# Layer probabilities summed on VectorE by groups of heads, tile 0's power ahead of the rotary tables, other filler matmuls, own banks for tile 1's first gate and factor blocks

## The chip, the cores and the metric

One Trainium2 chip, eight NeuronCores on two dies of four. Every core runs the same program on its own 256-row window of the sequence, and no core waits for another. The metric is the device time in microseconds of the slowest core. The kernel before took 128.81 us, the median of three runs (128.46 to 132.99).

## The reference

A cross-attention block and two layers of a local-attention block, all fp32:

- x (1024 x 128) is normalised and is the query of an attention over 6404 context rows; keys and values are projections of the same context. Width 128, one head. The result, projected, is added to x.
- Then, on the normalised sum y, two layers. Each shifts half of the features down by one token, projects to q, k and v (8 heads of 64), l2-normalises q and k, scales them by a learned vector, rotates them (rotary with xpos scale) and attends inside windows of 64 tokens that also see the window before; the heads' results are projected by `wo` and added. Then shift, layer norm, `h @ w1 + b1` split into a factor `a` and a gate `g` of 341 columns each, `a * gelu(g)`, `@ w2 + b2`, added.
- The two layers' result is added to the sum after the cross attention. That sum is the output.

In each layer the softmax is `prob = exp(score - max)`, divided by its sum over the keys.

## The kernel before

**Tiling.** A core holds 256 rows as two tiles of 128 (t = 0, 1). It owns the last 124 (core 0: 156) of them; the rows above are there because each layer looks one window back. Layer l needs from tile 0 only the last 64 rows (l = 0) or the last 32 (l = 1), `Q_FROM`. For tile 0 the heads stand beside each other, so that a tile 0 step has 4 heads' width in layer 0 and 2 in layer 1, group g = 2. Tile 1 works in two groups of 4 heads, g = 0 and 1.

**Cross attention (steps `c_...`).** The 51 key tiles come in 7 chunks (index c) for each query tile j. `c_score` is 8 matmuls into two banks, `c_keep` copies them out (ScalarE), `c_max` folds maxima (VectorE), `c_sub` and `c_exp` make probabilities, `c_weigh` multiplies by the values, and `c_uturn`, `c_ucopy`, `c_out`, `c_merge`, `c_pow` and `c_norm` finish a tile: transpose, copy, output projection, merge into x, the power -1/2 of the variance on GpSimd, normalise. `c_pow(j)` is the only step of the five last that GpSimd carries.

**The rotary tables.** GpSimd multiplies the rotary tables by the learned scales (`scale_table`, L1118 to L1125) once the DMA of tables and scales has landed (`ld_g`). This stands in program order ahead of every step of the list on GpSimd, so ahead of `c_pow(0)`.

**The order.** `AT` holds one number for each step, layer (or query tile) and tile; `ORDER` sorts the steps by it, and each engine runs its steps in that order (`run`). Only the sequence counts at run time. The waits are explicit semaphores. Each engine is a queue in order: a step that waits holds all behind it.

**Fillers.** `keep_busy` issues matmuls of a zeroed 128 x 128 tile that nothing reads, to keep TensorE occupied. `BUSY_FIRST` gives three counts in the preamble (before the Wq Wk product, before `make_q(0)`, before the first `c_score`), `BUSY_AT` gives counts ahead of steps. One fp32 matmul shows as two records. There are 13 + 23 = 36 fillers, 72 records.

**The layers.** `turn_y` (transpose), `proj_q/k/v`, `move_k` and `square_k` (ScalarE), `cos_k`, `add_k`, `scale_k`, `cos_q`, `sin_q`, `add_q` (VectorE), `sin_k` and the powers (GpSimd), `turn_q/k`, `scores`, `max` (VectorE), `exp` (`probs`, L1020: one ACTIVATE a head with `accum_out`, the sum of the row), `rz` (L1379, reciprocal of the sums), `turn_p` and `own` (transpose of the probabilities and its copy), `turn_z` and `copy_z` (transpose of the reciprocals and its copy), `weigh`, `norm_o`, `proj_o`, `add_o` (L1395). Then `shift`, `stats`, `pow_f`, `norm_f`, `turn_f`, `copy_f`, `gate` and `up` (L866: three blocks of up to 128 hidden columns each, gate in bank 2 and up in bank 0 of the tile), `gelu` (L1063), `mid` (L1416), `feed` (L879), `add_f` (L1424 in layer 0; L1426 and L1428 in layer 1: one add to y1, one to x), and the store (L521).

Of the kernel before, what the change touches and what calls it, by code (L numbers as in the profile page):

```python
# [67 lines left out]
    square_k2=((57.42,), (86.21,),),
    square_q=((59.37, 63.00,), (87.54, 90.29,),),
    cos_k2=((57.35,), (87.32,),),  # L70
    sin_k2=((57.35,), (86.34,),),
    sum_k2=((59.07,), (86.97,),),
    pow_k2=((59.82,), (87.44,),),
    add_k2=((60.11,), (87.91,),),
    scale_k2=((61.66,), (88.72,),),
    cos_q2=((60.92,), (89.05,),),
    sin_q2=((61.26,), (88.24,),),
    add_q2=((62.26,), (89.37,),),
    sum_q2=((63.28,), (88.51,),),
    pow_q2=((64.54,), (90.59,),),  # L80
    turn_q2=((63.31,), (90.07,),),
    turn_k2=((62.78,), (90.28,),),
    copy_q2=((64.02,), (90.79,),),
    copy_k2=((63.53,), (90.97,),),
    scores2=((64.44,), (91.38,),),
    max2=((65.86,), (92.30,),),
    exp2=((66.81,), (92.93,),),
    turn_p2=((68.77,), (93.87,),),
    own2=((69.54,), (94.82,),),
    rz2=((68.90,), (95.48,),),  # L90
    weigh2=((70.35,), (96.37,),),
    turn_z2=((69.32,), (95.91,),),
    copy_z2=((70.26,), (96.59,),),
    norm_o2=((71.20,), (97.00,),),
    proj_o2=((71.78,), (97.58,),),
    add_o=((73.04, 79.24,), (98.70, 105.09,),),
    shift=((73.46, 79.76,), (99.40, 105.51,),),
    stats=((74.04, 80.74,), (100.97, 106.49,),),
    pow_f=((74.78, 81.48,), (101.71, 107.23,),),
    norm_f=((77.50, 82.13,), (103.36, 107.88,),),  # L100
    turn_f=((77.90, 82.54,), (103.76, 108.28,),),
    copy_f=((78.23, 82.92,), (104.06, 108.67,),),
    gate=((79.02, 83.36,), (107.01, 109.11,),),
    up=((80.52, 84.10,), (106.27, 109.85,),),
    gelu=((79.98, 84.32,), (107.97, 110.07,),),
    mid=((81.48, 85.06,), (108.27, 110.81,),),
    feed=((81.80, 85.71,), (110.59, 111.33,),),
    add_f=((82.76, 86.67,), (111.63, 112.29,),),
    move_k0=((None, 62.42,), (None, 89.42,),),
    square_k0=((None, 62.13,), (None, 89.99,),),  # L110
    cos_k0=((None, 62.95,), (None, 89.83,),),
    sin_k0=((None, 62.83,), (None, 89.83,),),
    sum_k0=((None, 62.59,), (None, 90.50,),),
    pow_k0=((None, 63.59,), (None, 91.39,),),
    add_k0=((None, 64.04,), (None, 90.86,),),
    scale_k0=((None, 65.39,), (None, 93.06,),),
    cos_q0=((None, 64.37,), (None, 91.19,),),
    sin_q0=((None, 63.64,), (None, 91.52,),),
# [97 lines left out]
def xattn_ffn_kernel(nc, x, ctx_keys, ctx_1024, Wk, Wv, bv, Wq, bq, Wo, bo,  # L216
# [91 lines left out]
    with ExitStack() as ctx:  # L308
# [769 lines left out]
        def _(pool):  # L1078
# [402 lines left out]
```

## Time and profile before

| | |
|---|---|
| median of 3 runs | 128.81 us |
| the profiled execution's own time | 128.58 us |
| its span, slowest core (core 5) | 126.7 us |
| spans of the eight cores | 120.3 to 126.7 us |
| core 5 busy: PE, DVE, ACT, POOL | 117.0, 77.7, 66.8, 34.1 us |
| mean granted clock, core 5; others | 0.945; 0.984 to 1.000 |

The profiled execution took 1.88 us more than the span of its slowest core. PE is TensorE, DVE VectorE, ACT ScalarE, POOL GpSimd, SP the queue that issues transfers. Busy time of PE contains the fillers. A granted clock of 1.00 is 2.4 GHz, 0.50 is 1.2 GHz; it is given by core, and can be read for each stretch of a core.

### The profile page before, as it was taken

To read this page: it belongs to the slowest core of one execution; us is meant where nothing else is said; L and a number is where in the kernel's file an instruction comes from. 1 tells how busy PE (TensorE), PEld (TensorE's weight loads), DVE (VectorE), ACT (ScalarE), POOL (GpSimd) and SP (SyncE) were. 2 spreads that over 40 slices of the span, in tenths; PEclk is the share of its full clock that TensorE was granted. 3 is DMA by queue.
4 is the path that set the end of the run, shared out by engine and by line. 5 is a ranking of instruction groups with operands and counts; after the bars stand their busy time and mean duration, and the time that the engine had idled before them with its cause. 6 is when DMAs were issued, how large, how long until landed. Compare 5 with 4: busy or idle time off the path is not lost.

```text
span 126.7 us, 2636 instructions; the slowest of 8 cores (120.3 to 126.7 us)
## 1 busy us (share of the span) xinstructions
PE 117.0 (92%) x970; PEld 98.6 (78%) x970; DVE 77.7 (61%) x188; ACT 66.8 (53%) x154; POOL 34.1 (27%) x70
## 2 busy tenths in 40 slices
PE   6999999999999799999968999898997899989891
PEld 6899999899999799998545667796643567779771
DVE  2400047799999989671699985436499943442232
ACT  4213465545894266650617698941568744845320
POOL 1340000000002009600567981101259950010100
PEclk9999999999999999999999999999999655799869
DMA  2889999899875369331000000000000000000000
GB/s 74 156 211 297 318 315 246 239 269 286 258 180 72 73 154 298 68 46 13 8 0 0 0 0 3 5 0 0 5 3 0 0 0 5 0 0 5 0 0 26
DMA packets 16487, 11.51 MB, mean 91 GB/s; under 512 B 5193, under 2 KB 15066, under 8 KB 16474
## 3 DMA queue, kind: packets, MB, share of 16 engines
q1 hardware_dynamic: 16328, 11.27, 34.3%
q8 instruction: 8, 0.13, 0.5%
q10 hardware_dynamic: 146, 0.07, 0.2%
q14 instruction: 5, 0.04, 0.1%
HBM read 11.25 MB, written 0.08 MB: 89 GB/s over the span
## 4 chain that ended last, share of the span: by engine, by line
PE 57%; DVE 24%; issue 12%; ACT 3%; POOL 1%; POOLq 0%; DVEq 0%; ACTq 0%
PE psum L669 12%; PE psum L635 10%; DVE top L1233 7%; PE psum L592 6%; PE psum L866 4%; PE psum L835 3%; PE psum L879 3%; DVE lane L1238 3%; DVE near L1248 3%; PE psum L784 2%; PE psum L774 2%; PE psum L823 2%; PE psum L716 2%; PE psum L757 2%; ACT near L1020 1%
## 5 line engine op out<-in xcount | busy, mean ns | idle before, releaser
L635 PE MATMUL psum<-q_sb,near 128*128 128x128 f32 x204 | 24.6, 278 | 0.1
L635 PEld LDWEIGHTS psum<-q_sb,near 128*128 128x128 f32 x204 | 23.8, 194 | 0.5 <-ACT near L942 0.3
L592 PE MATMUL psum<-idle 128*128 128x128 f32 x72 | 14.9, 347 | 1.0 <-DVE idle L1189 1.0
L592 PEld LDWEIGHTS psum<-idle 128*128 128x128 f32 x72 | 12.5, 247 | 2.4 <-issue 1.4
L669 PE MATMUL psum<-far,near 128*128 128x129 f32 x102 | 12.1, 275 | 0.0
L669 PE MATMUL psum<-far 128*128 128x129 f32 x102 | 11.9, 275 | 0.0
L669 PEld LDWEIGHTS psum<-far 128*128 128x128 f32 x102 | 11.7, 192 | 0.0
L669 PEld LDWEIGHTS psum<-far,near 128*128 128x128 f32 x102 | 11.7, 192 | 0.0
L701 PE MATMUL psum<-wqkv_sb,hT 128*128 128x512 f32 (+1 forms) x18 | 9.1, 611 | 0.2 <-DVE hT L1285 0.2
L1113 POOL CAST mask_r<-mask 128x320 fp32r<-128x320 f32 x1 | 0.4, 449 | 32.1 <-DMA before_sb<-in_before_dram 32.1
L949 ACT ACTIVATE near<-near 128x1024 f32<-128x1024 f32 (+1 forms) x7 | 6.7, 980 | 4.5 <-DVE near L1248 4.5
L942 ACT COPY far<-psum 128x1024 f32<-128x1024 f32 x6 | 6.1, 1011 | 5.1 <-PE psum L635 5.1
L1151 POOL TENSOR_TENSOR far<-far,minus_half 128x4 f32<-128x4 f32 x8 | 8.6, 1079 | 0.5 <-DVE far L1299 0.5
L1020 ACT ACTIVATE prob<-psum,far 128x128 f32<-128x128 f32 x16 | 7.1, 459 | 2.3 <-DVE far L1371 2.3
L942 ACT COPY near<-psum 128x1024 f32<-128x1024 f32 x6 | 6.1, 1014 | 3.9 <-PE psum L635 3.9
L1248 DVE TENSOR_TENSOR far<-far,psum 128x1024 f32<-128x1024 f32 (+1 forms) x7 | 7.6, 1120 | 0.7 <-PE psum L656 0.6
L1233 DVE TENSOR_TENSOR top<-near 128x1024 f32<-128x1024 f32 x1 | 1.2, 1226 | 10.4 <-ACT near L942 10.4
L1248 DVE TENSOR_TENSOR near<-near,psum 128x1024 f32<-128x1024 f32 (+1 forms) x7 | 7.5, 1118 | 0.0
L949 ACT ACTIVATE far<-far 128x1024 f32<-128x1024 f32 (+1 forms) x7 | 6.5, 976 | 1.3 <-DVE far L1248 1.3
L1233 DVE TENSOR_TENSOR top<-top,near 128x1024 f32<-128x1024 f32 (+1 forms) x5 | 5.5, 1091 | 2.2 <-ACT near L942 2.2
L1140 POOL TENSOR_TENSOR near<-near,rotl 128x256 f32<-128x256 f32 (+1 forms) x4 | 2.7, 703 | 11.4 <-ACT near L977 11.4
L1233 DVE TENSOR_TENSOR top<-top,far 128x1024 f32<-128x1024 f32 (+1 forms) x5 | 5.4, 1087 | 0.2
(194 smaller groups left out, 224.5 us busy)
## 6 DMA issues: line engine op xcount, KB each, us to landing
far<-in_ctx_dram SPq DMA_DIRECT2D x5, 640.0 KB, 9.9
near<-in_ctx_keys_dram SPq DMA_DIRECT2D x5, 512.0 KB, 10.7
wqkv_sb<-in_L_ffn_wqkv_dram SPq DMA_DIRECT2D x1, 1536.0 KB, 10.8
w_sb<-in_L_ffn_w_dram SPq DMA_DIRECT2D x1, 682.0 KB
near<-in_ctx_keys_dram SPq DMA_DIRECT2D x2, 256.0 KB, 5.2
wo_sb<-in_L_ffn_wo_dram SPq DMA_DIRECT2D x1, 512.0 KB, 7.3
rotl<-in_rot_tab_dram SPq DMA_DIRECT2D x2, 128.0 KB, 3.7
w_sb<-in_L_ffn_w_dram SPq DMA_DIRECT2D x4, 64.0 KB
```

The costliest lines, as they stand in the source:

```text
L592: pe.matmul(into[:, 0:P], idle[:, :], idle[:, :], start=True, stop=True)
L635: m = pe.matmul(psum[:, 2 * (i % 2) + s // 4, s % 4 * P:(s % 4 + 1) * P], keyT[:, tile * P:(tile + 1) * P], q_sb[:, j * P:(j + 1) * P], st ...
L669: m = pe.matmul(psum[:, 6 + j, 0:D + 1], S[j][:, tile * P:(tile + 1) * P], vals[:, tile, 0:D + 1], start=tile == 0, stop=tile == KT)
L701: m = pe.matmul(proj_bank(t, i)[r, :], hT[l][:, t * P + r.start:(t + 1) * P], wqkv_sb[:, l, i * INNER:(i + 1) * INNER], start=True, stop=True)
L835: m = pe.matmul(out_bank(t)[r, 0:D], oT[t][:, c, r], wo_sb[:, l, c, :], start=c == 0, stop=c == H // 2 - 1)
L866: m = pe.matmul(bank(t, 2 * kind)[0:w, b * P:b * P + n], w1_sb[:, l, kind * HID + c0:kind * HID + c0 + w], h2T[t][:, 0:n], start=True, sto ...
L942: act.copy(S[j][:, cols_of(c)].rearrange("p (a b) -> p a b", a=2), psum[:, 2 * (i % 2):2 * (i % 2) + 2, 0:n // 2 * P]).then_inc(kept, 1)
L949: act.activation(S[j][:, cols_of(c)], S[j][:, cols_of(c)], ACT.Exp, scale=SCALE).then_inc(prob_ready, 1)
L1020: m = act.activation(prob[t][:, hd, P - w:P], score_bank(g, e % 2)[:, (e // 2) * w:(e // 2 + 1) * w], ACT.Exp, bias=nb[t][:, hd:hd + 1], s ...
L1151: m = pool.tensor_tensor(rinv[t][:, k, hs], ss[t][:, k, hs], minus_half[:, hs], ALU.pow)
L1233: dve.tensor_tensor(top[:, j, 0:n], S[j][:, cols_of(0)] if c == 1 else top[:, j, 0:n], S[j][:, cols], ALU.max).then_inc(topped, 1)
L1248: dve.tensor_tensor(s, s, psum[:, 4 + j, P:2 * P].unsqueeze(1).broadcast_to([P, len(chunks[c]), P]), ALU.subtract).then_inc(lowered, 1)
```

## The change

- `probs` loses `accum_out`. The step `rz` gains a `tensor_reduce` over the keys of the group's heads (VectorE, 4 heads x 128, for tile 0 of layer 1 2 heads x 64), with a wait for it, ahead of the reciprocal.
- The scaling of the rotary tables moves into `c_pow(0)`, behind its power, and goes k before q in each layer; `sin_k`, `cos_k`, `cos_q` and `sin_q` wait for the table they read instead of for all four.
- The two adds at the end of layer 1 are parted: x + y1 is made in `add_o`, and the last step is a single add of the feed's bank.
- Tile 1's gate block 0 and factor block 0 get banks of their own and are made first (gate 0, factor 0, gate 1, 2, factor 1, 2), with two increments of the semaphores each, so that `gelu` and `mid` of block 0 start on them alone.
- `BUSY_FIRST` goes from [7, 2, 4] to [7, 0, 2], and `BUSY_AT` from 23 fillers in 14 places to 42 in 21: 51 fillers where there were 36.
- `AT` is another order. Around the merge: `turn_y(0, 0)` stood ahead of `c_weigh(1, 5)` and now stands behind the last `c_weigh`; `proj_k(0, 0)` stood ahead of `c_uturn(1)` and now `proj_q(0, 0)` and then `proj_k(0, 0)` stand behind `c_out(1)`, so that tile 1's merge is ahead of tile 0's `cos_k2` on VectorE. In layer 0 `turn_z2` and `copy_z2` follow `weigh2`, and `rz0` stands ahead of `max1`. In layer 1 `proj_v(1, 1)` stands ahead of `turn_k2` and `scores2`.

```diff
-    turn_y=((51.22, 60.23,), (83.18, 87.32,),),
+    turn_y=((55.49, 59.70,), (83.21, 87.36,),),
...
-BUSY_AT = {("w_turn", 0, 0): 1, ("turn_y", 0, 1): 5, ("proj_k", 0, 1): 2, ("scores2", 0, 0): 2, ("turn_q1", 0, 1): 1,
-    ("turn_p1", 0, 1): 1, ("feed", 0, 0): 1, ("turn_y", 1, 0): 1, ("scores2", 1, 0): 2, ("turn_p0", 1, 1): 1,
-    ("turn_p1", 1, 1): 1, ("shift", 1, 1): 2, ("turn_f", 1, 1): 1, ("gate", 1, 1): 2}
-BUSY_FIRST = [7, 2, 4]
+BUSY_AT = {("w_turn", 0, 0): 1, ("c_uturn", 1, 0): 1, ("c_out", 1, 0): 1, ("turn_y", 0, 1): 6, ("proj_k", 0, 1): 3,
+    ("scores2", 0, 0): 4, ("scores0", 0, 1): 2, ("turn_k1", 0, 1): 1, ("turn_p1", 0, 1): 3, ("turn_f", 0, 0): 2,
+    ("feed", 0, 0): 1, ("turn_y", 1, 0): 1, ("gate", 0, 1): 2, ("scores2", 1, 0): 1, ("turn_q0", 1, 1): 2,
+    ("turn_k0", 1, 1): 1, ("scores0", 1, 1): 1, ("turn_z0", 1, 1): 1, ("shift", 1, 1): 2, ("turn_f", 1, 1): 3,
+    ("gate", 1, 1): 3}
+BUSY_FIRST = [7, 0, 2]
...
+        def hidden_bank(t, kind, b):
+            if t == 0:
+                return bank(t, 2 * kind)[:, b * P:(b + 1) * P]
+            if b == 0:
+                return bank(t, 1 + kind)[:, 0:P]
+            return bank(t, 3 * kind)[:, (b - 1) * P:b * P]
...
+            def gate(l, t):
...
+                    hidden(1, l, t, 0).then_inc(gate_pe[t], 1)
+                    hidden(0, l, t, 0).then_inc(up_pe[t], 1)
+                    for b in range(1, NBLK):
+                        m = hidden(1, l, t, b)
+                    m.then_inc(gate_pe[t], 1)
...
-                                           ACT.Exp, bias=nb[t][:, hd:hd + 1], scale=rinv[t][:, 0, hd:hd + 1],
-                                           accum_out=z[t][:, hd:hd + 1])
+                                           ACT.Exp, bias=nb[t][:, hd:hd + 1], scale=rinv[t][:, 0, hd:hd + 1])
...
             def c_pow(j, b):
                 powers(NT + j, slice(j, j + 1))
+                if j == 0:
+
+                    pool.wait_ge(ld_g, 16 * G_LOADS)
+                    link(pool.tensor_scalar(sc_b[:, 0, :, :], sc_b[:, 0, :, :], QK_SCALE, None, ALU.mult))
+                    for l in range(DEPTH):
+                        for k in (1, 0):
+                            scale_table(l, k)
...
                     dve.wait_ge(p_ready[g], nth(f"exp{g}", l, t))
+                    link(dve.tensor_reduce(z[t][:, hs], prob[t][:, hs, P - n_keys(l, t):P], AX_X, ALU.add))
                     dve.reciprocal(rz[t][:, hs], z[t][:, hs]).then_inc(rz_ready[g], 1)
...
+                if l + 1 == DEPTH:
+
+                    dve.tensor_tensor(x_sb[r, t, :], x_sb[r, t, :], y1[l][r, t, :], ALU.add).then_inc(x_part, 1)
...
-                    dve.tensor_tensor(last[t][r, :], bank(t, 1)[r, 0:D], y1[l][r, t, :], ALU.add).then_inc(y_ready, 1)
-                    dve.wait_ge(y_ready, i)
-                    dve.tensor_tensor(x_sb[r, t, :], x_sb[r, t, :], last[t][r, :], ALU.add).then_inc(x_out, 1)
+                    dve.wait_ge(x_part, t + 1)
+                    dve.tensor_tensor(x_sb[r, t, :], bank(t, 1)[r, 0:D], x_sb[r, t, :], ALU.add).then_inc(x_out, 1)
```

## Rows read from the trace of the kernel before

**Rows 1.** The view of the cores: span, mean granted clock.

```profile
core 2: 123.6 us, clock 0.984
core 3: 120.6 us, clock 1.000
core 5: 126.7 us, clock 0.945
```

**Rows 2.** Busy time by stretch, core 5: stretch, engines, PEclk, DMA share, GB/s.

```profile
104.00:106.00 2.00, 2.00 (x30) 1.71 (x30) 0.29 (x1) 1.85 (x9) 0.00 (x0) 0.50 0.04 8
...
120.00:122.00 2.00, 2.00 (x10) 1.71 (x10) 0.04 (x1) 0.87 (x3) 0.00 (x0) 0.50 0.00 0
```

**Rows 3.** Timeline, core 5, VectorE: start us, us, instruction, what it waited for.

```profile
91.23 0.29 DVE L1424 TENSOR_TENSOR y<-psum,yatt 128x128 f32<-128x128 f32 x1 [0.58 <-PE psum L879]
...
114.90 0.29 DVE L1395 TENSOR_TENSOR yatt<-psum,y 128x128 f32<-128x128 f32 x1 [0.97 <-PE psum L835]
...
124.42 0.29 DVE L1428 TENSOR_TENSOR x_sb<-x_sb,far 128x128 f32<-128x128 f32 x1
```

**Rows 4.** Timeline, core 3, VectorE: the same three instructions.

```profile
90.91 0.29 DVE L1424 TENSOR_TENSOR y<-psum,yatt 128x128 f32<-128x128 f32 x1 [0.58 <-PE psum L879]
...
110.41 0.29 DVE L1395 TENSOR_TENSOR yatt<-psum,y 128x128 f32<-128x128 f32 x1 [0.97 <-PE psum L835]
...
118.32 0.29 DVE L1428 TENSOR_TENSOR x_sb<-x_sb,far 128x128 f32<-128x128 f32 x1
```

**Rows 5.** Timeline, core 5, 5 to 10 us, TensorE and ScalarE.

```profile
5.43 0.27 ACT L912 COPY qT<-psum 128x128 f32<-128x128 f32 x1
5.84 1.23 PE L592 MATMUL psum<-idle 128*128 128x128 f32 x4
...
7.57 2.06 PE L592 MATMUL psum<-idle 128*128 128x128 f32 x8
...
7.94 0.37 ACT L916 ACTIVATE q_sb<-psum,pre 128x128 f32<-128x128 f32 x1
...
9.42 0.63 PE L635 MATMUL psum<-q_sb,near 128*128 128x128 f32 x2
```

**Rows 6.** Timeline, core 4: key tile 4 at the start of the scores.

```profile
8.84 0.71 PE L635 MATMUL psum<-q_sb,near 128*128 128x128 f32 x4 [0.37 <-DMA near<-in_ctx_keys_dram]
```

**Rows 7.** Waits, core 2, 50 to 62 us: total, times, longest.

```profile
DVE y L1205 <- POOL rstd L1089: 1.9, 1, 1.9
```

**Rows 8.** Timeline, core 2, GpSimd: the tables' first instruction, and the power behind them.

```profile
50.20 0.55 POOL L1116 TENSOR_SCALAR sc_b<-sc_b 128x128 f32<-128x128 f32 x1 [9.00 <-DMA sc_b<-in_L_ffn_k_scale_dram]
...
54.72 0.57 POOL L1089 TENSOR_TENSOR rstd<-rstd,minus_half 128x1 f32<-128x1 f32 x1
```

**Rows 9.** Timeline, core 1, around tile 1's merge.

```profile
61.35 1.25 DVE L1291 TENSOR_TENSOR near<-near,rotl 128x512 f32<-128x512 f32 x1 [1.05 <-ACT near L977]
...
61.47 0.49 PE L680 MATMUL psum<-wvb,uT 128*128 128x128 f32 x2 [0.15 <-ACT uT L953]
```

**Rows 10.** Busy time by stretch, core 3, layer 0's attention.

```profile
67.00:73.00 6.00, 5.45 (x57) 3.74 (x56) 5.93 (x20) 4.27 (x15) 5.73 (x9) 1.00 0.00 0
```

**Rows 11.** Timeline, core 1, ScalarE: two heads' exponentials.

```profile
71.74 0.46 ACT L1020 ACTIVATE near<-psum,near 128x128 f32<-128x128 f32 x1 [0.17 <-DVE near L1371]
72.10 0.19 ACT L1020 ACTIVATION_READ_ACCUMULATOR near<-psum,near 128x1 f32 x1
72.19 0.45 ACT L1020 ACTIVATE near<-psum,near 128x128 f32<-128x128 f32 x1
```

**Rows 12.** Timeline, core 7, VectorE: a reduction of 512 columns out of SBUF.

```profile
61.13 0.68 DVE L1299 TENSOR_REDUCE near<-near 128x8 f32<-128x512 f32 x1
```

**Rows 13.** Timeline, core 7, TensorE: five fillers at full clock.

```profile
60.27 1.28 PE L592 MATMUL psum<-idle 128*128 128x128 f32 x10
```

**Rows 14.** Timeline, core 3: tile 1's gelu and product in layer 1.

```profile
115.69 0.88 ACT L1063 ACTIVATE far<-psum,b1c 128x128 f32<-128x128 f32 x3 [1.08 <-PE psum L866]
...
116.36 0.86 DVE L1416 SCALAR_TENSOR_TENSOR mid<-psum,b1c,far 128x128 f32<-128x128 f32 x3 [2.22 <-PE psum L866]
```

More of the change, by code:

```diff
@@ L68 @@
[L68 to L118, printed above, removed]
@@ new lines @@
+    proj_v=((59.84, 62.78,), (87.50, 90.63,),),
+    move_v=((60.93, 67.46,), (88.59, 94.72,),),
+    move_k2=((59.00,), (86.25,),),
+    square_k2=((59.50,), (85.97,),),
+    square_q=((58.13, 62.67,), (87.58, 90.60,),),
+    cos_k2=((59.63,), (87.04,),),
+    sin_k2=((59.63,), (86.67,),),
+    sum_k2=((60.45,), (86.38,),),
+    pow_k2=((61.20,), (87.43,),),
+    add_k2=((61.42,), (88.16,),),
+    scale_k2=((63.04,), (88.61,),),
+    cos_q2=((61.08,), (89.21,),),
+    sin_q2=((58.90,), (88.94,),),
@@ new lines @@
+    copy_z2=((72.40,), (97.13,),),
+    norm_o2=((72.81,), (97.52,),),
+    proj_o2=((73.53,), (97.86,),),
+    add_o=((74.65, 79.25,), (98.98, 105.19,),),
+    shift=((75.82, 79.79,), (99.40, 105.61,),),
+    stats=((76.40, 80.77,), (101.13, 106.59,),),
+    pow_f=((77.14, 81.51,), (101.87, 107.33,),),
+    norm_f=((77.79, 82.16,), (102.84, 107.98,),),
+    turn_f=((78.34, 82.57,), (104.27, 108.38,),),
+    copy_f=((78.67, 82.96,), (104.58, 108.76,),),
+    gate=((79.05, 83.40,), (106.37, 109.20,),),
@@ new lines @@
+    up=((80.55, 84.14,), (107.11, 109.94,),),
+    gelu=((80.32, 84.36,), (107.33, 110.16,),),
+    mid=((81.51, 85.10,), (108.26, 110.90,),),
+    feed=((81.83, 85.75,), (110.68, 111.42,),),
+    add_f=((82.79, 86.74,), (111.72, 112.38,),),
+    move_k0=((None, 62.08,), (None, 89.46,),),
+    square_k0=((None, 61.80,), (None, 90.03,),),
+    cos_k0=((None, 62.70,), (None, 89.87,),),
+    sin_k0=((None, 62.85,), (None, 89.87,),),
+    sum_k0=((None, 62.35,), (None, 90.56,),),
+    pow_k0=((None, 63.61,), (None, 91.49,),),
@@ new lines @@
+    own0=((None, 72.86,), (None, 100.17,),),
+    rz0=((None, 71.95,), (None, 99.28,),),
+    weigh0=((None, 74.43,), (None, 101.32,),),
+    turn_z0=((None, 72.90,), (None, 100.24,),),
+    copy_z0=((None, 76.56,), (None, 102.07,),),
+    norm_o0=((None, 77.02,), (None, 102.48,),),
+    scores1=((None, 70.04,), (None, 96.91,),),
+    max1=((None, 73.17,), (None, 98.11,),),
+    exp1=((None, 74.12,), (None, 99.06,),),
+    turn_p1=((None, 75.36,), (None, 100.86,),),
+    own1=((None, 76.04,), (None, 101.54,),),
@@ L407, in xattn_ffn_kernel @@
         frs = [carve(t, 1) for t in range(NT)]
-        last = [carve(t, D) for t in range(NT)]
         h2T = [carve(t, P) for t in range(NT)]
@@ L453, in xattn_ffn_kernel @@
         hn_pe, h2T_ready = sem("hn_pe"), sem("h2T_ready")
-        gate_pe, up_pe, gelu_ready, mid_ready = sem("gate_pe"), sem("up_pe"), sem("gelu_ready"), sem("mid_ready")
+        gelu_ready, mid_ready = sem("gelu_ready"), sem("mid_ready")
+        gate_pe, up_pe = ([sem(f"{s}_pe{t}") for t in range(NT)] for s in ("gate", "up"))
         w2_pe, y_ready = sem("w2_pe"), sem("y_ready")
@@ L902, in _ @@
                      proj_o0=proj_o(0), proj_o1=proj_o(1), proj_o2=proj_o(2),
-                     shift=shift, turn_f=turn_f, gate=hidden(1, gate_pe), up=hidden(0, up_pe), feed=feed), keep_busy_for)
+                     shift=shift, turn_f=turn_f, gate=gate, up=up, feed=feed), keep_busy_for)
         @block.scalar
```

210 lines of the change are left out of this document (110 added, 100 removed).

## The prediction

> **What bounds the kernel now.** I read the cores first. They run the same program, and only core 5 is long: 126.7 us, where core 3 takes 120.6 and core 2 123.6 [rows 1]. Its mean granted clock is the lowest. Then the stretches: core 5's TensorE was granted 0.50, the lower level of 1.2 GHz, in the middle of layer 1 and again in the tail, 1.00 between [rows 2]. Then the timeline, for what this costs. From layer 0's last add to layer 1's `add_o` core 5 takes 114.90 - 91.23 = 23.67 us [rows 3], core 3 at full clock 110.41 - 90.91 = 19.50 [rows 4]: the fall in layer 1 costs **4.17 us**. From there to the last add it is 9.52 against 7.91: the fall in the tail costs **1.61 us**. So the time is that of the one core whose clock fell in layer 1; TensorE at full clock is not a bound there, as before the fall it had waited for VectorE, which is busy 5.93 of 6.00 us in layer 0's attention and about as dense at the head of layer 1 [rows 10]. The first phase (scores and weighing of the context) is TensorE's own work, so that whatever moves its start moves all behind it.
>
> The sum is made on this execution, 128.58 us = core 5's span of 126.7 + 1.88. The median of the runs is 0.23 higher.
>
> **The change, part by part, on core 5.**
>
> 1. *Preamble fillers, 2 + 2 fewer.* `make_q(0)` could start at 5.70, when its input is copied, and stands behind two fillers; the scores' query is ready at 8.31, and four fillers run from 7.57 to 9.63, the first score at 9.42 [rows 5]. Two more fillers cost (2.06 - 1.23) / 2 = 0.42 each, so the scores start 4 x 0.42 = 1.7 us earlier. TensorE is then still at 1.2 GHz (0.42 a filler; 1.28 / 5 = 0.26 at most at full clock [rows 13]), so until the clock rises 1.7 us of work gets done that is worth half: **-0.9**. Ends: -1.7, and +0.7 if the thinner preamble lets the clock rise later, with the first chunk's 8 matmuls still at the lower level (8 x 0.2 = 1.6 lost). I take the middle, since the gap that opens is filled with real matmuls. On a core that is at full clock by then nothing is won: key tile 4 is not there before 8.84 [rows 6].
>
> 2. *Tile 0's power ahead of the tables.* On core 2 VectorE waited 1.9 us for it [rows 7], because the tables' scales had landed at 50.20 and the power came behind them at 54.72 [rows 8]; 0.57 of that is the power itself. It gives core 2 about 1.2 us, core 5 nothing (0). What is queued behind the tables now is `sin_k` and tile 1's power: the tables take 54.72 - 50.20 = 4.5 us and need to be done when the first `cos_k2` starts, 61.35 in [rows 9]. They have 2 us to spare. With that cover gone each us late would be a us.
>
> 3. *Tile 1's merge ahead of tile 0's `cos_k2`.* The output product starts at 61.47 and is done at 61.96, and VectorE is in `cos_k2` from 61.35 until 62.60 [rows 9]: the merge is 0.6 us late by that, and some 0.5 more by the projection of k and its copy, which go ahead of the transposes. That is -1.1, but `cos_k2`'s 1.25 us and all of tile 0's head now come into the stretch where VectorE has no gap [rows 10]. **0**; ends -1.1 and +1.25.
>
> 4. *Sums on VectorE.* A head's ACTIVATE starts 0.45 after the last one; the reading of the accumulator starts 0.36 after its ACTIVATE and is what the next one waits for [rows 11]. Without it the spacing is 0.36 and the last reading goes too: 3 x 0.09 + 0.1 = 0.35 for four heads. The reduction of 4 x 128 columns costs 0.68 [rows 12] plus some 0.1 for its wait. The reciprocals now come about 0.4 later and the probabilities 0.35 earlier, the transposes of the probabilities and their copy cover most of that, and `weigh` starts about when it did. Of the five reductions one in layer 0 stands ahead of `max1` in the stretch without a gap: +0.78, less 0.35: **+0.4**. Ends: -0.7 (both exponentials of the chain, all sums hidden) and +2.8 (4 x 0.78 + 0.35 - 0.7). The Trainium skill, ScalarE: Activation LUTs, section "What ACT_TABLE_LOAD costs", has an ACTIVATE with an immediate scale and bias at 186 ns + 0.833 ns a column, 93 ns more for each pointer operand, and back-to-back ones overlapping by 93: 386 ns spacing here, an estimate, 0.26 won for four heads in place of 0.35, and the sum 0.1 higher. The row's 0.46 for one is near its 479.
>
> 5. *19 more fillers behind the preamble.* One costs at most 0.26 [rows 13]. Each stands ahead of a matmul group that waits for another engine, as the gaps of TensorE in the stretch of [rows 10] allow (5.45 busy of 6.00 with pipelined ends counted). Hidden but for a few: **+0.3**. Ends: 0 and 19 x 0.26 = 4.9.
>
> 6. *The tail.* One add of 0.29 and its link go: 0.33. `mid`'s three products start together at 116.36 when all of `up` is there, 0.67 after gelu starts [rows 14]; block 0 now goes ahead, and the last product waits for gelu only: 0.26. One more filler ahead of `gate`: 0.1 back. **-0.5**. Ends -0.6 and +0.2. The early add of x in `add_o` (0.29) runs while VectorE waits for the shift. The narrower table waits cost nothing.
>
> Sum of 1 to 6: -0.9 + 0 + 0 + 0.4 + 0.3 - 0.5 = **-0.7**.
>
> 7. *The clock.* In layer 1 five fillers stand where proj_v and three were, two more ahead of the gates of tile 0, and the tail goes from five fillers to eight. The fall of core 5 came after the thinnest stretch of layer 1's head; that is where five fillers now stand one by one between short products. I take it that this fall goes on every core and the tail's does not everywhere: **-4.17**. The order of the tail is hardly denser: its fillers go where TensorE waits 0.4 to 0.5 us.
>
> Forecast: 128.58 - 4.17 - 0.7 = 123.7; the median stands 0.2 above: **123.9 us**. Core 2, next in line, ends up beside it: 123.6 - 1.2 - 0.7 = 121.7 of span, 123.6 of time.
>
> **The rivals.**
>
> A. *The fall in layer 1 stays on one core of eight.* For: the head of layer 1 is still VectorE's, the fillers are few and proj_v leaves the place it filled; all runs shown are near 128.5 or above, so with eight cores it was met each time. Against: where the fall began there are now short products with a filler ahead of each, and they hold off nothing that was ready. Time: 128.8 - 0.7 = 128.1, no difference; where that core's tail stays at full clock, 126.5. The Trainium skill, TensorE: Matmul & The Clock Gate, section "What's actually happening", says that the activity counter is free-running and does not restart with the kernel. By that rule the same program falls in one place on one core and elsewhere on the next; the trace agrees, with 23.67 us on core 5 and 19.50 on core 3 for the same instructions.
>
> B. *Both falls go on all cores.* Then 1.61 more: 122.3.
>
> C. *Slower: fillers in the way.* At the lower clock a filler takes 0.42, and those in front of a product that is ready delay it. If the fall stays on one core (A), it runs some ten of the added fillers at 0.42, and nine others at 0.26: up to 6.5 us. It decides against the change from (0.7 + 2.6) / 0.42 = 8 exposed ones. With ten exposed: 128.1 + 4.2 = 132.3. Against: the fillers stood in waits of the order they replace, and PE's own gaps were short.
>
> D. *The sums cost more than they give*, with the fall gone: all reductions exposed, 123.9 + 2.4 = 126.3.
>
> **How the numbers follow.** About 2% is what a measurement of this kernel can tell from no change: 126.2 to 131.4. Forecast 0.48; A 0.24; B 0.12; C 0.07; D 0.09. Faster: 0.48 + 0.12, 0.04 of D, 0.05 of A: 0.69. Same: 0.24 (A and D's rest). Slower: 0.07. The range takes in B and A, low 122.0, high 128.3. The likeliest case's own range, by the ends of 1 to 6 taken together in their nearer halves, is 122.6 to 125.6.
>
> **What would show it.** In the changed kernel's profile: no core granted 0.50 between layer 0's last add and layer 1's `add_o`, and 19.5 us for that stretch on all (A: 23 on one). The first score on slow-clock cores at 7.8 rather than 9.4, the long run of scores 0.9 earlier. VectorE's wait for tile 0's power down to the 0.57 of the power and its hand-over on every core. No reading of an accumulator, ACTIVATEs 0.36 apart, five new reductions of 0.68 (one shorter). From tile 1's merge to layer 0's last add longer by about the 1.1 us that the merge is earlier. 7.4 for the tail at full clock. It is wrong if fillers sit ahead of products whose inputs were ready, if the preamble's clock rises later, or if the fall comes back anywhere in the layers.

## The result

The changed kernel takes **122.86 us** (median of 4 runs, 122.77 to 123.03) against 128.87 for the kernel before (4 runs beside it, 128.46 to 132.99): a ratio of **0.954, 95% interval 0.952 to 0.957**. Forecast were 123.9 us and a range of 122.0 to 128.3. The medians in the table of experiments are over all runs of a kernel; in some runs two or more cores of a die are disturbed at a mean clock under 0.91, and these cores are not counted as fallen there.

The cores of the profiled execution (122.77 us) after; columns as in [rows 1]:

```profile
core 0: 120.9 us, clock 1.000
core 1: 120.6 us, clock 1.000
core 2: 120.5 us, clock 1.000
core 3: 119.7 us, clock 1.000
core 4: 118.9 us, clock 1.000
core 5: 119.5 us, clock 1.000
core 6: 120.9 us, clock 0.984
core 7: 120.4 us, clock 1.000
```

No core is long any more (core 6 has its 0.984 from the preamble). The stages of core 3 after, on VectorE's timeline: tile 0's merge, tile 1's merge, layer 0's last add, layer 1's `add_o` of tile 1 and the sum ahead of time behind it, the last add:

```profile
50.23 0.35 DVE L1293 SCALAR_TENSOR_TENSOR x_sb<-psum,zt,x_sb 128x128 f32<-128x128 f32 x1 [0.51 <-DVE zt L1288]
...
59.11 0.35 DVE L1293 SCALAR_TENSOR_TENSOR x_sb<-psum,zt,x_sb 128x128 f32<-128x128 f32 x1 [0.53 <-PE psum L694]
...
90.88 0.29 DVE L1459 TENSOR_TENSOR y<-psum,yatt 128x128 f32<-128x128 f32 x1
...
109.90 0.29 DVE L1427 TENSOR_TENSOR yatt<-psum,y 128x128 f32<-128x128 f32 x1 [0.87 <-PE psum L849]
110.23 0.29 DVE L1431 TENSOR_TENSOR x_sb<-x_sb,yatt 128x128 f32<-128x128 f32 x1
...
117.42 0.29 DVE L1462 TENSOR_TENSOR x_sb<-psum,x_sb 128x128 f32<-128x128 f32 x1 [0.57 <-PE psum L909]
```

The differences of these starts are the same on all eight cores within 0.03 us. Beside those of before (its core 3 at full clock by [rows 4], core 5 by [rows 3]), in us:

| stretch | before, full clock | before, core 5 | after, every core |
|---|---|---|---|
| start to tile 0's merge, slowest core | 52.4 | 52.2 | 51.4 |
| tile 0's merge to tile 1's | 10.16 | 10.16 | 8.88 |
| tile 1's merge to layer 0's last add | 28.90 | 28.90 | **31.78** |
| to layer 1's `add_o` of tile 1 | 19.50 | **23.67** | 19.02 |
| to the last add | 7.91 | **9.52** | 7.52 |

Of the 5.8 us that the slowest core's span lost, 4.17 and 1.61, together 5.78, are the two falls of the clock, and 0.8 is the start. The stages at full clock, from tile 0's merge to the last add, went from 66.47 to 67.20: **0.7 longer**. The whole gain is clock and start; layer 0 gave back more than the other stages won. Which edit did which is what the experiments ask.

How large the gain is hangs on how often the kernel before falls. Its median was 128.58 us in the seven runs beside e1 to e4, 128.72 in the seven beside e5 to e8 and 127.23 in the seven beside e9 to e12. The three of these 21 runs in which no core's mean clock was under 0.975 took 124.5, 126.0 and 126.5 us.

### The profile page after: what moved, and what is told of

The parts are those of the page before. It is cut to its first block, busy times and chain, and to the rows that moved or that the text cites. A ratio compares the mean times of both kernels' runs of the same rounds, so it can differ in the third digit from the quotient of the medians.

```text
span 120.9 us, 2694 instructions; the slowest of 8 cores (118.9 to 120.9 us)
## 1 busy us (share of the span) xinstructions
PE 114.0 (94%) x1000; PEld 97.4 (81%) x1000; DVE 80.1 (66%) x194; ACT 64.9 (54%) x132; POOL 34.0 (28%) x70
## 4 chain that ended last, share of the span: by engine, by line
PE 60%; DVE 22%; issue 5%; DMA 4%; ACT 4%; POOL 2%; SPq 1%; DVEq 0%; POOLq 0%
PE psum L683 13%; PE psum L649 12%; DVE top L1264 7%; PE psum L606 6%; PE psum L876 5%; DMA near<-in_ctx_keys_dram 4%; DVE lane L1269 3%; DVE near L1279 3%; PE psum L849 3%; PE psum L730 2%; PE psum L715 2%; PE psum L909 2%; PE psum L788 2%; PE psum L837 2%; PE psum L798 2%
## 5 line engine op out<-in xcount | busy, mean ns | idle before, releaser
L649 PE MATMUL psum<-q_sb,near 128*128 128x128 f32 x204 | 25.6, 286 | 0.8 <-DMA near<-in_ctx_keys_dram 0.7
L649 PEld LDWEIGHTS psum<-q_sb,near 128*128 128x128 f32 x204 | 24.8, 201 | 1.2 <-ACT q_sb L946 0.9
L606 PE MATMUL psum<-idle 128*128 128x128 f32 x102 | 17.5, 304 | 1.0 <-DVE idle L1220 1.0
L606 PEld LDWEIGHTS psum<-idle 128*128 128x128 f32 x102 | 15.0, 212 | 3.0 <-issue 1.6
L1118 POOL TENSOR_TENSOR rstd<-rstd,minus_half 128x1 f32<-128x1 f32 x4 | 2.2, 556 | 18.9 <-DVE rstd L1233 18.9
L1050 ACT ACTIVATE prob<-psum,far 128x128 f32<-128x128 f32 x16 | 6.0, 460 | 1.2 <-DVE far L1402 1.2
## 6 DMA issues: line engine op xcount, KB each, us to landing
near<-in_ctx_keys_dram SPq DMA_DIRECT2D x5, 512.0 KB, 10.6
```

The source lines that it names most:

```text
L606: pe.matmul(into[:, 0:P], idle[:, :], idle[:, :], start=True, stop=True)
L649: m = pe.matmul(psum[:, 2 * (i % 2) + s // 4, s % 4 * P:(s % 4 + 1) * P], keyT[:, tile * P:(tile + 1) * P], q_sb[:, j * P:(j + 1) * P], st ...
L1050: m = act.activation(prob[t][:, hd, P - w:P], score_bank(g, e % 2)[:, (e // 2) * w:(e // 2 + 1) * w], ACT.Exp, bias=nb[t][:, hd:hd + 1], s ...
```

## The experiments

Milestones are the instructions named above; "layer 0" is from tile 1's merge to its last add. Times of stages are at full clock, of the profiled execution. "Fell" counts the cores, over all runs, whose mean granted clock lay between 0.91 and 0.975. In the kept profiles that is a fall in layer 1 (0.945 on before's core 5), or one between the merges (0.972 on e7's core 3), or falls in layer 0 and the tail (0.971 on e8's core 1). A fall in the tail alone leaves a core at 0.984 and isn't counted; in the profile of before cores 2, 4 and 7 have it. Before has 42 counted cores of 168 in the 21 runs beside the experiments, in 18 of the 21; 22 of the 42 are at 0.96 or below.

| kernel | median us | between merges | layer 0 | layer 1 | tail | fell |
|---|---|---|---|---|---|---|
| after | 122.86 | 8.88 | 31.78 | 19.02 | 7.52 | 0 of 32 |
| e1 old fillers | 123.05 | 8.87 | 30.98 | 19.30 | 7.52 | 0 of 32 |
| e2 before, new fillers | 126.48 | 10.04 to 14.66 | 29.60 | 19.50 | 7.92 | 1 of 32 |
| e3 ScalarE's sums | 123.20 | 8.87 | 32.31 | 19.00 | 7.52 | 0 of 32 |
| e4 old fillers in layer 0 | 122.13 | 8.88 | 31.11 | 19.02 | 7.52 | 0 of 32 |
| e5 before, new order | 130.73 | 8.71 to 12.01 | 31.83 | 18.87 | 7.91 | 23 of 48 |
| e6 old order and fillers | 128.06 | 9.62 | 30.21 | 20.08 | 7.52 | 12 of 40 |
| e7 tables first | 126.69 | 8.71 to 14.96 | 31.78 | 19.03 | 7.52 | 2 of 40 |
| e8 no fillers | 128.29 | 8.88 | 30.80 | 19.02 | none at full clock | 30 of 32 |
| e9 old fillers, ScalarE's sums | 126.34 | 8.88 | 31.37 | 18.94 | 7.52 | 4 of 40 |
| e10 old preamble | 123.69 | 8.88 | 31.78 | 19.03 | 7.52 | 0 of 32 |
| e11 two last adds | 122.89 | 8.87 | 31.78 | 18.71 | 7.91 | 0 of 32 |
| e12 old order, ScalarE's sums, new fillers late | **121.02** | 9.62 | 28.90 | 19.55 | 7.52 | 0 of 32 |

**e1, the old fillers in the kernel after.**

```diff
-BUSY_AT = { ... 42 fillers at 21 places ... }
+BUSY_AT = { ... the 23 of before ... }
```

> The kernel after with the 23 fillers of before at their old places (the three in the preamble stay at the new places). Theory (the clock is the gain, and the added fillers hold it): on at least one core the granted clock falls again to 1.2 GHz in layer 1 (19.0 us there becomes about 23.7) or in the tail (7.5 becomes about 9.1); layer 0, from tile 1's merge to its last add, loses fillers and is shorter than 31.8 us by at most 2.9; the time is 124 to 127 us. Rival (the new order holds the clock, the fillers only cost): all cores stay at 2.4 GHz, layer 0 is shorter and the time is 120 to 122.5 us.

No core fell in four runs, so the theory that the clock needs the added fillers did not hold in this order. They cost 0.80 in layer 0 and give 0.28 back in layer 1. The time is still not below that of after: the stages are 0.5 shorter (66.67 against 67.20), but core 3 of the profiled execution has its first merge at 52.87, and the four runs go from 122.17 to 123.59.

**e2, the new fillers in the kernel before.** The same exchange the other way round.

> The kernel before with the 42 fillers of after (preamble as before): no other edit. Theory: the falls of the clock in layer 1 and in the tail are gone on all cores; from 128.6 that is -5.8, and the added fillers cost between 0 and 2.9 in layer 0: 123 to 125.7 us. Rival (the clock was held by the new order or the new sums as much as by the fillers): core 5 or another still falls to 1.2 GHz in layer 1, 127 to 129 us.

In the profiled execution no core falls in layer 1 or in the tail. One core in 32, in another run, has a mean clock of 0.973; that run wasn't traced, and it may be a fall between the merges as on e7's core 3 (0.972). So in the old order the new fillers are enough. Layer 0 pays 0.70 for them. The time is above the 123 to 125.7 expected: the start is later (first merge at 53.88 on core 7), and core 1 needed 14.66 us between its merges, see e7.

**e3, ScalarE's sums.**

```diff
-  ACT.Exp, bias=..., scale=...)
+  ACT.Exp, bias=..., scale=..., accum_out=z[t][:, hd:hd + 1])
-  link(dve.tensor_reduce(z[t][:, hs], prob[t][:, hs, ...], AX_X, ALU.add))
```

> The kernel after with the layers' sums of probabilities back on ScalarE (accum_out of the exponentials; no reductions on VectorE); order and fillers stay. Theory A (the reductions are part of what layer 0 lost, 28.90 to 31.78 us): layer 0 is shorter by 0.7 to 2, the time 121 to 122.2 us. Theory B (what ScalarE saves and VectorE adds cancel, and the loss in layer 0 is the fillers'): within 0.4 us of 122.9. Rival C (the sums on VectorE are a gain of their own): 123.5 or more.

Layer 0 is 0.53 longer without VectorE's reductions. In the new order with the new fillers they are a small gain; the time, 0.34 above after, is near theory B.

**e4, layer 0's fillers as before.**

> The kernel after, with the context's and layer 0's fillers as before (12 of them in place of 24); those of layer 1 and of the tail stay new. Theory (the ten added in layer 0 stand in its chain): from tile 1's merge to layer 0's last add 29.5 to 30.5 us in place of 31.8; if the clock then stays at 2.4 GHz in layer 1 the time is about 121.2 us, and if the fillers of layer 0 are what holds it there, one core falls and it is 124 to 126. Rival (the fillers of layer 0 cost nothing, the order costs the 2.9): layer 0 stays at 31.8 and the time at 122.9, or above if the clock falls.

Layer 0 goes to 31.11, short of the 29.5 to 30.5 expected, and the clock stays: 0 of 32 cores fell. So ten of the fillers in layer 0 cost 0.67 and aren't needed for the clock, and the two in the context cost nothing between the merges (8.88 in both). Of the 2.88 that layer 0 lost the ten are a quarter. The two fillers ahead of layer 0's last gate are 0.13 more (31.11 against 30.98 in e1); the order and the sums must be the rest.

**e5, the order alone, in the kernel before** (the table of due times of after, nothing else).

> The kernel before with the new order of the steps alone (its 23 fillers, ScalarE's sums, GpSimd's tables ahead of the power, the old tail and the old preamble stay). Theory (the new order holds the clock in layer 1, as the run with the new order and the old fillers did): no core at 1.2 GHz in layer 1. At 2.4 GHz: 8.9 us between the merges, 31.5 in layer 0 (31.0 and 0.5 for the sums), 19.5 in layer 1, 7.9 in the tail: from core 5's first merge at 52.2 that is 120.0, and 4.2 behind it: 124.2 us, up to 3 more where the tables are late, 1.6 more if the tail's fall stays. Rival (the order needs the new sums, tables or tail with it): a core falls in layer 1, 127 us or more.

The theory did not hold: 23 of 48 cores fell, and the median is 2.0 above that of the kernel before beside it (128.72). So the order does not hold the clock by itself. In the profiled execution three cores fell in layer 1 (21.8 instead of 18.87) and seven in the tail (9.4 to 9.5).

**e6, the order and the fillers of before in the kernel after.**

> The kernel after with the order and the 23 fillers of before; its tables behind tile 0's power, its sums on VectorE, its banks, its last adds and its preamble stay. Theory (order or fillers, one of the two, is needed for the clock): a core falls to 1.2 GHz in layer 1, and its time is 120.9 + 4.2 = 125 us. Rival (the tables, the sums or the tail hold the clock): all cores at 2.4 GHz; the merges 10.2 apart, layer 0 28.4, layer 1 19.2, the tail 7.5, so from the first merge at 51.4 116.7 and 4.2 behind it: 120.9 us, which is faster than after.

Falls as in the kernel before; the tables, sums and banks don't hold the clock either. The only differences to e1 are the order and what follows from it, so with the old fillers it is the order that decides: 0 of 32 cores there, 12 of 40 here. TensorE's stretches of 2 us behind layer 0's last add, first of core 1 here, then of core 3 here, then of core 5 after (stretch, busy, granted clock, DMA share, GB/s):

```profile
94.80:96.80 2.00, 1.45 (x23) 1.00 0.00 0
96.80:98.80 2.00, 1.17 (x5) 0.92 0.00 0
98.80:100.80 2.00, 1.92 (x10) 0.50 0.00 0
```

```profile
94.71:96.71 2.00, 1.45 (x23) 1.00 0.00 0
96.71:98.71 2.00, 1.17 (x5) 1.00 0.00 0
```

```profile
94.70:96.70 2.00, 2.00 (x25) 1.00 0.00 0
96.70:98.70 2.00, 1.81 (x13) 1.00 0.00 0
98.70:100.70 2.00, 2.00 (x29) 1.00 0.00 0
```

On core 1 TensorE goes to 1.2 GHz behind stretches with 1.45 and 1.17 us of work in 2 us each. On core 3 they hold the same and the clock stays, as on cores 4 to 7: the thin stretch is where the clock falls, but it does not say on which core. After, the same two hold 2.00 and 1.81, of which the fillers ahead of `scores0`, `turn_q0` and `turn_k0` are a part. (In e1 they hold 1.81 and 1.14, in e12 1.23 and 1.77, and neither fell.) The loss is 3.7 us in layer 1 (23.80 against 20.08) and 1.6 in the tail (9.12 against 7.52).

And this kernel shows what VectorE's sums cost in the old order. VectorE's timeline, core 3 of e6 (its tile 1's merge is at 60.50), from tile 0's maxima to tile 1's first:

```profile
68.61 0.75 DVE L1396 TENSOR_REDUCE near<-psum 128x2 f32<-128x256 f32 x2
...
71.67 0.68 DVE L1408 TENSOR_REDUCE near<-near 128x4 f32<-128x512 f32 x1
72.38 0.18 DVE L1409 RECIPROCAL near<-near 128x4 f32<-128x4 f32 x1
72.47 0.39 DVE L1328 TENSOR_REDUCE far<-far 128x4 f32<-128x256 f32 x1
72.78 0.41 DVE L1382 SCALAR_TENSOR_TENSOR far<-far 128x256 f32<-128x256 f32 x1
73.11 0.75 DVE L1396 TENSOR_REDUCE far<-psum 128x2 f32<-128x256 f32 x2
```

None of the instructions from 68.61 to 73.11 has a wait: the sum's 0.68 stands whole ahead of tile 1's maxima.

**e7, the tables ahead of tile 0's power again.**

```diff
-  def c_pow(j, b): powers(...); if j == 0: <scale the tables>
+  <scale the tables>
+  def c_pow(j, b): powers(...)
```

> The kernel after with GpSimd's scaling of the tables ahead of tile 0's power again, all else as after. By the prediction's step 2 it costs only where the tables' operands land late: about 1.2 us on such a core, nothing on the others. Theory from the run of before with the new fillers (core 1 needed 14.7 us between its merges in place of 10.2): the wait is up to 4.5 us and falls on another core each time, the time is 124 to 126 us and scatters. Rival (it hides): 122.9 within 0.4.

The wait did not hide, and the median is above the 124 to 126 expected: five of eight cores in the profiled execution took 10.6 us or more between their merges. GpSimd and VectorE, core 3 of e7, then TensorE by stretches of 2 us:

```profile
51.93 0.55 POOL L1156 TENSOR_SCALAR sc_b<-sc_b 128x128 f32<-128x128 f32 x1 [10.24 <-DMA sc_b<-in_L_ffn_k_scale_dram]
...
56.43 0.57 POOL L1118 TENSOR_TENSOR rstd<-rstd,minus_half 128x1 f32<-128x1 f32 x1
```

```profile
57.04 0.35 DVE L1235 TENSOR_SCALAR y<-x_sb,mv,rstd 128x128 f32<-128x128 f32 x1 [4.51 <-POOL rstd L1118]
57.30 1.68 DVE L1278 TENSOR_TENSOR far<-far,psum 128x1024 f32<-128x1024 f32 x2
...
66.41 0.35 DVE L1292 SCALAR_TENSOR_TENSOR x_sb<-psum,zt,x_sb 128x128 f32<-128x128 f32 x1 [0.58 <-PE psum L694]
```

```profile
56.00:58.00 2.00, 0.28 (x3) 1.00 0.26 41
58.00:60.00 2.00, 0.34 (x1) 0.62 0.25 52
60.00:62.00 2.00, 2.00 (x11) 0.50 0.11 1
62.00:64.00 2.00, 2.00 (x11) 0.50 0.01 4
64.00:66.00 2.00, 1.87 (x11) 0.68 0.00 0
```

The chain is longer than the prediction drew it. VectorE stands at `y` for 4.5 us, and behind it in its queue are tile 1's last score subtractions (L1278). Without them ScalarE has no exponentials, TensorE no weighing; it idles from 56.3 to 59.7 and then does the last of the weighing at 1.2 GHz. In after VectorE waits 0.7 us for this power on every core, so 4.5 - 0.7 = 3.8 us of wait become 14.96 - 8.88 = **6.1 us**. The scales were late on other cores in the profiles of before and of e2, so the scatter of the runs (124.4 to 128.9 for the undisturbed) is likely theirs; only one of the five was traced.

**e8, no filler behind the preamble** but that of `w_turn`.

> The kernel after without any filler behind the preamble, but for the one of w_turn (1 in place of 42). Theory (fillers are needed for the clock somewhere, and the 23 of before are enough in the new order): one or more cores fall to 1.2 GHz in a layer, 125 us or more, while layer 0 at 2.4 GHz is 30.0 to 30.8 us. Rival (the new order alone holds it): no fall, 121 to 122 us.

30 of 32 cores fell. In the profiled execution cores 1, 3 and 7 fell in layer 0 (31.7 instead of 30.80) and not in layer 1, core 4 in both, the others in layer 1, and all eight in the tail. Fillers are needed in the new order too; the 23 of before were enough in e1.

**e9, the old fillers and ScalarE's sums in the kernel after** (e1 and e3 together).

> The kernel after with the 23 fillers of before and the sums back on ScalarE. Theory (VectorE's sums are what kept the clock in the run with the new order and the old fillers, since the same order and fillers with ScalarE's sums, the old tables and the old tail fell on three cores): cores fall to 1.2 GHz in layer 1 or in the tail, 125 us or more. Rival (the tables or the tail's banks kept it): no fall; layer 0 31.5 to 31.8 us, layer 1 18.9, the tail 7.5: 123.0 to 123.5 us.

In the profiled execution (122.08 us) no core fell, in three of the five runs one or two did. 4 of 40 cores here and 0 of 32 in e1 are too near each other to say that VectorE's sums make the difference. Why e5, which has also the old tables, tail and preamble, fell so much oftener (23 of 48) isn't settled.

**e10, the preamble's fillers as before.**

```diff
-BUSY_FIRST = [7, 0, 2]
+BUSY_FIRST = [7, 2, 4]
```

> The kernel after with the preamble's nine fillers as before (7, 2 and 4 in place of 7, 0 and 2). By the prediction's step 1 (-0.9, from -1.7 to +0.7): first merges on the slow cores at 51.8 to 52.4 in place of 51.4, and 123.3 to 123.8 us. Rival (the start is set by when the keys and weights land): the same times within 0.3 us of 122.9. Rival (they hold the clock in the preamble): faster, the first scores at 2.4 GHz on every core.

The median is 0.83 above after (0.80 above e11, which ran beside it and takes the time of after). Cores 5 and 6 have their first merge at 52.2, core 7 at 53.7, where the slowest of after has it at 51.4. TensorE's start on core 7 here and on core 2 of after:

```profile
6.28 1.22 PE L606 MATMUL psum<-idle 128*128 128x128 f32 x4
7.29 0.64 PE L615 MATMUL psum<-qT,pre 128*128 128x128 f32 x2
...
8.01 2.05 PE L606 MATMUL psum<-idle 128*128 128x128 f32 x8
9.85 0.64 PE L649 MATMUL psum<-q_sb,near 128*128 128x128 f32 x2
```

```profile
5.59 0.80 PE L615 MATMUL psum<-qT,pre 128*128 128x128 f32 x2
...
6.46 1.20 PE L606 MATMUL psum<-idle 128*128 128x128 f32 x4
7.46 0.63 PE L649 MATMUL psum<-q_sb,near 128*128 128x128 f32 x2
```

**e11, the last add in two again**, the banks stay split.

```diff
-  # add_o: x + y1 ahead of time
-  dve.tensor_tensor(x_sb, x_sb, y1, ADD).then_inc(x_part, 1)
-  dve.tensor_tensor(x_sb, bank(t, 1), x_sb, ADD)
+  dve.tensor_tensor(last, bank(t, 1), y1, ADD);  dve.wait_ge(y_ready, ...)
+  dve.tensor_tensor(x_sb, x_sb, last, ADD)
```

> The kernel after with the last add in two again, one behind the other; the banks stay split. By the prediction's step 6 the tail goes from 7.52 to 7.85 us (+0.33, one more add of that size), and the time to 123.2; the tail of before, 7.91, then leaves 0.06 for the banks and the fillers in place of 0.26 less 0.1. Rival (the adds overlap with the transfer out, or the sum ahead of time costs as much on VectorE): 7.5.

The tail grew as expected, to 7.91, but the time did not: layer 1 is 18.71 in place of 19.02. The rival was right in its second half: the sum ahead of time takes 0.31 in layer 1 and wins 0.39 behind it. The 0.31 fits tile 0's sum (0.29), which stands in VectorE's queue ahead of tile 1's `add_o`. And with the split banks the tail is 7.91, exactly what it is without them (7.91 in before with five fillers in the tail, 7.92 in e2 with eight).

**e12, the old order with ScalarE's sums, the new fillers in layer 1 and the tail only**, and after's tables, tail and preamble.

> The order of before and ScalarE's sums in the kernel after; its tables behind the power, its banks, last adds and preamble stay; the context's and layer 0's fillers are those of before, layer 1's and the tail's are the new ones. Two questions. Theory 1 (the fillers in layer 1 and the tail hold the clock there, wherever the others are): no core falls. Rival: a core falls in layer 1, 125 us or more. Theory 2 (of the 0.8 us that the old order lost with VectorE's sums and the late tables, from the first merge to the end of layer 0, 39.83 against 39.06, the sums are the cause): 39.1 here, then 19.5 and 7.5, from 51.4 117.5, in all 121.7 us, faster than after. Rival (the tables behind the power are the cause): 39.8 here and 122.4 us.

121.02 us (120.87 to 121.19, 4 runs), less than the 121.7 expected. No core fell. That is 1.9 us less than e11, which ran beside it and takes the time of after (122.89), and the stages say nearly the same: 65.59 from tile 0's merge to the last add against 67.20. Against e4, whose fillers are the same, it is 65.59 against 66.53: 0.9 for the order and the sums together. VectorE's first maxima behind tile 1's merge, e12's core 3 and after's:

```profile
59.43 0.35 DVE L1294 SCALAR_TENSOR_TENSOR x_sb<-psum,zt,x_sb 128x128 f32<-128x128 f32 x1
...
67.53 0.75 DVE L1399 TENSOR_REDUCE near<-psum 128x2 f32<-128x256 f32 x2
```

```profile
60.11 0.42 DVE L1330 TENSOR_REDUCE near<-near 128x4 f32<-128x256 f32 x1
60.45 0.48 DVE L1349 TENSOR_TENSOR near<-psum,rotl 128x128 f32<-128x128 f32 x2
...
69.76 0.75 DVE L1398 TENSOR_REDUCE near<-psum 128x2 f32<-128x256 f32 x2
```

From tile 1's merge to tile 0's maxima 8.10 us here, 10.65 after. The maxima are 2.55 later after, and that is most of the 2.88 that layer 0 lost.

## Why the prediction held, and where it did not

The direction, the range and the main cause were right: most of the time came from the fall of the clock in layer 1. The median came out 1.0 below the forecast, 0.6 above rival B's 122.3. That it came so near is partly luck: steps 2 to 6 cost 0.5 more than forecast, and the fall of the tail, forecast to stay, gave 1.6. By the prediction's steps:

1. **Preamble, -0.9.** Right. e10 measures 0.83, and the slow cores' first scores start at 7.5 to 7.9 where 7.8 was forecast and 9.42 stood on core 5 [rows 5].

2. **Tile 0's power, 1.2 on core 2 and 0 on core 5: the step was under-sized.** The sum followed core 5 alone. Which core gets its scales late changes from run to run (cores 0, 2, 4 and 6 in the profile of before, with waits of 1.7 to 3.3 us; 1 and 3 in e2's, 0 and 3 and 5 to 7 in e7's), and the cost is not the wait but the wait and TensorE's fall behind it: up to 6.1 us. With the falls in the layers gone this would have become the bound: e7's undisturbed runs are at 124.4 or more. In after the wait is 0.7 on all eight cores, as the prediction's sign had it. The edit also gives every core of the old order 0.54 between its merges (10.16 to 9.62, e6 and e12). That `sin_k` would stand behind the tables without harm held.

3 and 4. **The order 0 and the sums +0.4: neither is a number of its own.** From tile 0's merge to layer 1's `add_o`, with 12 fillers in layer 0 (e12 has two more, ahead of layer 0's last gate, and the new ones in layer 1):

| | ScalarE's sums | VectorE's sums |
|---|---|---|
| old order | 38.52 + 19.55 = 58.07 (e12) | 39.83 + 20.08 = 59.91 (e6) |
| new order | 40.25 + 18.94 = 59.19 (e9) | 39.85 + 19.30 = 59.15 (e1) |

The two fillers and the new ones of layer 1 don't upset the comparison: before and e2, with the old order and ScalarE's sums, both have 19.50 in layer 1, and before's layer 0 is e12's 28.90.

In the old order the sums cost 1.8, 1.3 in layer 0 and 0.5 in layer 1: one reduction stands in the dense stretch of [rows 10], as step 4 said, and the others aren't hidden in layer 0 or 1, as it had hoped. In the new order they cost nothing (with the new fillers they gain 0.5, e3), but that order costs 1.1 by itself. Step 3 named the price that came: tile 0's head moves out of the time in which VectorE waits for the weighing into the stretch without a gap. VectorE is busy 3.96 us between the merges where it was 5.06, and 23.11 in layer 0 where it was 19.98 (core 3 of each): 3.13 more, and the 1.10 that moved and three reductions of 0.68 are 3.14. Step 3 set against this the merge's own gain at equal size. It gains 0.74 (9.62 to 8.88) and the maxima come 2.1 us later behind it (10.21 in e9 against 8.10). Together the two steps were put at +0.4 and are +1.1 (0.9 with e4's fillers). The prediction's own sign, layer 0 longer by about 1.1 us, came out at 2.88.

The exponentials did come closer. ScalarE's timeline, core 3 of after, four heads, and two heads with their reading in e12:

```profile
70.74 1.50 ACT L1050 ACTIVATE near<-psum,near 128x128 f32<-128x128 f32 x4
```

```profile
72.35 0.46 ACT L1050 ACTIVATE prob<-psum,far 128x128 f32<-128x128 f32 x1
72.70 0.20 ACT L1050 ACTIVATION_READ_ACCUMULATOR prob<-psum,far 128x1 f32 x1
72.80 0.46 ACT L1050 ACTIVATE prob<-psum,far 128x128 f32<-128x128 f32 x1
```

That is (1.50 - 0.46) / 3 = 0.35 from head to head against 0.45, as [rows 11] had it: the prediction's 0.36, and not the 0.386 that it worked out as an estimate from the Trainium skill, ScalarE: Activation LUTs, "What ACT_TABLE_LOAD costs".

5. **The fillers, +0.3: mis-sized, +0.5.** 0.80 in layer 0 less 0.28 in layer 1 (e1), and none in the tail. Ten of them aren't needed for the clock (e4).

6. **The tail, -0.5: wrong.** It is -0.39 in the tail and +0.31 in layer 1, -0.08 in all (e11). The early sum was put at nothing because VectorE waits for the shift; that may be so for tile 1's, but layer 1 lost one such add. The 0.26 of the split banks did not come. Core 3 of after: TensorE's gates and factors, VectorE's two rows of tile 1's products, TensorE's feed; then TensorE's two rows on core 3 of before:

```profile
114.17 1.57 PE L876 MATMUL psum<-far,w_sb 128*128 128x128 f32 x12
...
115.14 0.35 DVE L1451 SCALAR_TENSOR_TENSOR mid<-psum,b1c,far 128x128 f32<-128x128 f32 x1 [1.58 <-ACT far L1092]
115.67 1.71 PE L909 MATMUL psum<-w_sb,mid 128*32 128x128 f32 x12
115.81 0.60 DVE L1451 SCALAR_TENSOR_TENSOR mid<-psum,b1c,far 128x128 f32<-128x128 f32 x2 [0.31 <-PE psum L876]
```

```profile
114.75 1.57 PE L866 MATMUL psum<-far,w_sb 128*128 128x128 f32 x12 [0.26 <-ACT far L1056]
...
116.25 1.71 PE L879 MATMUL psum<-w_sb,mid 128*32 128x128 f32 x12
```

Block 0 goes ahead, but the last two still wait for TensorE's factor products, not for gelu. In [rows 14] all three waited for them. Counted from the gates' start, the last product ends at 2.24 in place of 2.47 us, and that gain is lost: the feed products of both tiles are busy for 1.71 us on end in both kernels and end at 3.21 in both. The step took VectorE's products for the end of the tail, where TensorE's feed was.

7. **The clock, -4.17: right in layer 1, and the tail's fall went too.** That it stays was a guess and is the largest miss: 1.61. The profile of before has it on four cores (2, 4, 5 and 7, 9.52 us each), that of after on none; in the other three runs, without a trace, no span is above 121.2 us. The mechanism was right in half. New fillers are enough: e2 has them in the old order, and e12 has only those of layer 1, of the tail and the two ahead of layer 0's last gate, and fell on none of 32 cores, where e6 fell on 12 of 40 (e6 differs from e12 in the sums too). Whether those at the head of layer 1 decide, as the step says, isn't shown, since no run has them alone. (The two fillers that the step puts ahead of the gates of tile 0 stand ahead of those of tile 1, at the end of layer 0.) But the step gave the order no part in it, and in after the new fillers weren't needed: e1 keeps the clock with the old ones, in layer 1 and in the tail, while e6, which differs from it in the order alone, falls in layer 1 on two of eight cores and in the tail on seven. Why the order does this, which sums it needs with 23 fillers (e1 and e9 are too near), and the cause of e5's rate are open.

Added up: steps 2 to 6 were +0.2 at full clock behind the start, with core 5's 10.16, and measured +0.7; the tail's fall was -1.61 on top of it. The misses partly cancelled: 0.5 - 1.6 + 0.1 for the start is 1.0 below the forecast.

Rival A did not occur in any run of after. Its ground, that the same program falls on one core and not on the next, is what 18 of the 21 runs of before show. By the Trainium skill, TensorE: Matmul & The Clock Gate, "What's actually happening", the counter runs free of the kernel's start; the runs agree, with 42 fallen cores of 168 that ran the same instructions. Rival B had half the mechanism: both falls went, and layer 0 took back what it had not counted. C did not come: the 12 fillers more in layer 0 cost 0.80, 0.07 each. D did not come in after's order; in the old order the sums would have cost 1.8.

## What to carry to other kernels

Where the slowest of eight cores sets the time, a wait that only some cores have, or have in some runs, must be priced on the worst core: its cost was 6.1 us where the one core read showed none. A filler has to be tried for its place: in this kernel ten of the 42 cost 0.67 us and could go without a core falling, and new ones almost only in layer 1 and the tail, where TensorE's work ran thin ahead of the falls, were enough in the old order (e12). Two edits that move work to and from the same engine are to be tried in all four pairs before either is kept: each of the two was part of after, and the kernel with neither, e12, is 1.8 us faster, about 0.7 of it by the ten fillers that it leaves out. And a kernel that falls on some cores in some runs is to be judged by many runs: the same kernel before had medians of 127.2 and 128.7 us in two sets of seven.

## What the runs showed of the hardware

A late transfer cost more than its lateness. On e7's core 3 TensorE idled for 3.4 us, from 56.28 to 59.66. Its granted clock fell in this wait, at about 58.5, and came back behind 65.0, so that the end of the weighing, 5.1 us, ran at 1.2 GHz.

The same thin stretch of work does not bring every core down. In e6's profiled execution two cores fell behind 1.45 and 1.17 us of work in 2 us each, and five kept 2.4 GHz behind the same two numbers.

In the preamble of e10's core 7 the granted clock reads 1.00 from 6 to 16 us, while a record of its fillers at 8.01 takes 2.05 / 8 = 0.26 us where [rows 13] have 1.28 / 10 = 0.13. At the start of a program the durations say more of TensorE's rate than that column does.

Reading the accumulator takes ScalarE 0.20 us a head, half of it on the path to the next head. A reduction of the same four heads on VectorE takes 0.68. In the old order the sums were cheaper on ScalarE, by 1.8 us in the two layers; in the new order with the new fillers they were 0.5 cheaper on VectorE (e3). The busy times don't tell: in layer 0 of the kernel before ScalarE is busy 18.2 of 28.9 us and VectorE 20.0.
